# Loading the second x chunk ahead of Wk's first half, and projecting Q whole before K, in a graph attention kernel

**Profiler page.** The page is one execution under the profiler, slowest core; times in us unless marked ns, Lnnn a source line. Parts: engine busy times, 40 slices in busy tenths (PEclk is TensorE's granted clock), DMA queues, the critical chain, the costliest instruction groups (busy, mean ns, idle before and its releaser), DMA issues.

```text
span 106.7 us, 2354 instructions; the slowest of 8 cores (104.2 to 106.7 us)
## 1 busy us (share of the span) xinstructions
PE 95.9 (90%) x803; PEld 69.5 (65%) x803; DVE 82.0 (77%) x221; ACT 74.3 (70%) x182; POOL 30.5 (29%) x35
## 2 busy tenths in 40 slices
PE   5869768999899999999999999999999999999810
PEld 2225427889688888537997663797876638689600
DVE  1236399899899799587999791999999949949461
ACT  4210327999998998964999886899998567684000
POOL 2000470005950002921577000700000004699220
PEclk9995899999999999999999999999999999999985
DMA  2689618988785699940055860000000060000622
GB/s 52 151 220 318 228 48 201 205 177 270 170 207 125 164 351 290 264 117 0 0 124 121 201 151 0 3 6 0 0 0 0 6 197 3 0 6 0 194 101 98
DMA packets 9322, 12.72 MB, mean 119 GB/s; under 512 B 1120, under 2 KB 4704, under 8 KB 9312
## 3 DMA queue, kind: packets, MB, share of 16 engines
q1 hardware_dynamic: 9168, 12.46, 44.3%
q10 hardware_dynamic: 144, 0.13, 0.4%
HBM read 5.24 MB, written 1.05 MB: 59 GB/s over the span
## 4 chain that ended last, share of the span: by engine, by line
PE 71%; DVE 12%; DMA 5%; issue 5%; ACT 2%; SPq 1%; POOLq 1%; POOL 1%; DVEq 1%
PE tr_ps L319 23%; PE sc_ps L294 13%; PE av_ps L372 10%; PE work_ps L350 5%; PE work_ps L325 5%; DMA w_in<-in_L_gnn_Wk 5%; DVE probs L765 5%; DVE probs_t L780 3%; PE work_ps L363 3%; PE av_ps L399 2%; PE work_ps L336 2%; PE work_ps L338 2%; PE work_ps L340 2%; PE work_ps L422 1%; PE sc_ps L465 1%
## 5 line engine op out<-in xcount | busy, mean ns | idle before, releaser
L655 ACT ACTIVATE probs<-probs,row_min 128x512 f32<-128x512 f32 x64 | 46.1, 723 | 5.7 <-DVE row_min L765 5.6
L765 DVE CUSTOM_DVE_ANT_0 probs<-sc_ps,mask 128x512 f32<-128x512 f32 x63 | 42.3, 686 | 5.0 <-PE sc_ps L294 3.8
L319 PE MATMUL tr_ps<-ident,probs 128*128 128x128 f32 x256 | 38.7, 274 | 2.2 <-DVE probs_t L780 1.1
L319 PEld LDWEIGHTS tr_ps<-ident,probs 128*128 128x128 f32 x256 | 30.9, 140 | 9.0 <-DVE probs_t L780 2.4
L294 PE MATMUL sc_ps<-stacks 96*128 96x512 f32 x60 | 27.5, 458 | 0.0
L665 ACT COPY probs_t<-tr_ps 128x512 f32<-128x512 f32 x33 | 19.0, 579 | 6.4 <-PE tr_ps L319 6.0
L780 DVE COPY probs_t<-tr_ps 128x512 f32<-128x512 f32 x31 | 21.3, 686 | 1.4 <-PE tr_ps L319 1.4
L294 PEld LDWEIGHTS sc_ps<-stacks 96*128 96x128 f32 x60 | 11.3, 189 | 6.0 <-issue 4.8
L997 POOL TENSOR_SCALAR mask<-adj_in 128x512 bf16<-128x512 int32 x4 | 7.7, 1927 | 17.4 <-DMA adj_in<-in_adj 11.1
L655 ACT ACTIVATION_READ_ACCUMULATOR probs<-probs,row_min 128x1 f32 x64 | 12.4, 193 | 0.0
L372 PE MATMUL av_ps<-probs_t,v_sb 128*32 128x512 f32 x96 | 11.5, 596 | 0.0
(11 more groups left out here) (109 smaller groups left out, 128.5 us busy)
## 6 DMA issues: line engine op xcount, KB each, us to landing
stacks<-qk_parts SPq DMA_DIRECT2D x48, 128.0 KB, 2.5
xt_in<-in_x_t SPq DMA_DIRECT2D x4, 256.0 KB, 3.1
adj_in<-in_adj SPq DMA_DIRECT2D x4, 256.0 KB, 7.4
x_res<-in_x SPq DMA_DIRECT2D x2, 512.0 KB, 5.1
adj_in<-in_adj SPq DMA_DIRECT2D x1, 1024.0 KB, 8.9
out<-w_in SPq DMA_DIRECT2D x1, 512.0 KB, 3.4
out<-adj_in SPq DMA_DIRECT2D x3, 128.0 KB, 1.7
w_in<-in_L_gnn_Wq SPq DMA_DIRECT2D x2, 128.0 KB, 5.0
```

Of the source, the lines that this page charges most:

```text
L319: last = pe.transpose(tr_ps[:, s % 2, cols(m)], probs[:, s % SLOTS, cols(m)], ident[:])
L655: act.activation(probs[:, s % SLOTS, :], probs[:, s % SLOTS, :], ACT.Exp, bias=row_min[:, s:s + 1], scale=-1.0, accum_out=den[:, g, HG * t ...
L765: start_met(dve.tensor_tensor_reduce(probs[:, s % SLOTS, :], scored(b, s), mask[:, t, :], 1.0, 3.0e38, ALU.add, ALU.min, row_min[:, s:s + ...
```

**Old kernel.**

- time, median of 3 runs: 108.9 us (107.72 to 109.02)
- profiled execution: its time, span of its slowest core (core 4): 109.03 us, 106.7 us
- spans of the other cores: 104.2 to 105.4 us
- mean granted TensorE clock, core 4 / the others: 0.969 / 0.986 to 0.998
- busy on core 4: TensorE, VectorE, ScalarE, GpSimd: 95.9, 82.0, 74.3, 30.5 us
- chain that ended last, by engine: TensorE 71%, VectorE 12%, DMA 5%
- TensorE busy in 22 to 40, 40 to 60, 60 to 80, 95 to 107 us: 17.47 of 18, 20.00 of 20, 19.40 of 20, 6.27 of 12 us

**Reference program.**

```python
def heads(t): return t.reshape(b, n, 8, 32).transpose(0, 2, 1, 3)   # x: (16, 512, 256) f32, adj: (16, 512, 512) int32
q, k, v = heads(x @ Wq), heads(x @ Wk), heads(x @ Wv)
scores = einsum('bhnd,bhmd->bhnm', q, k) / sqrt(32)
attn = softmax(where(adj[:, None], scores, -inf), axis=-1)
out = einsum('bhnm,bhmd->bhnd', attn, v).transpose(0, 2, 1, 3).reshape(b, n, 256)
y = x + relu(out) @ Wo
result = (y - mean(y)) / sqrt(var(y) + 1e-5)          # over the last axis
```

**Patch.** The load of the second x chunk goes ahead of that of Wk's first half. Q of group 0 is projected with chunk 0, six zero-tile products follow, then chunk 1 of Q; after two more zero-tile products K follows with both chunks. Wq's second half is split after the first Q and K: its high part on ScalarE, its low part on VectorE behind the parts of Q and K. Most pieces of work between the steps of graph 0 move by one or two steps, in graph 1 most of the attention products of group 1 of graph 0 move from step 5 to step 3, and some pieces near the end move by one to five steps.

```diff
             load_w("q0", wq)
+            load_x(0, 1)
             load_w("k0", wk)
-            load_x(0, 1)
             load_w("q1", wq)
...
             project_qk_first(0, 0, work_ps[:, 1, :], (0,))
+            keep_busy(6)
+            project_qk_first(0, 0, work_ps[:, 1, :], (1,))
             keep_busy(2)
-            project_qk_first(1, 0, work_ps[:, 0, :], (0,))
-            keep_busy(3)
-            project_qk_first(0, 0, work_ps[:, 1, :], (1,))
-            project_qk_first(1, 0, work_ps[:, 0, :], (1,))
+            project_qk_first(1, 0, work_ps[:, 0, :])
             first_scores()
...
-                        if s == 0:
+                        if s == 1:
                             project_qk_first(1, 1, work_ps[:, 1, :], (1,))
-                        if s == 2:
+                        if s == 3:
                             pe.wait_ge(s_whi["v"], 1)
...
-                        if s == 5:
+                        if s == 3:
                             attend(0, 1, (1,))
-                        if s == 5:
+                        if s == 3:
                             attend(0, 1, (2,))
                         if s == 5:
                             attend(0, 1, (3,))
...
             act.copy(qk_parts[:, 0, HIGH[0], P:], work_ps[:, 1, P:]).then_inc(s_qkhi, 1)
+            act.wait_ge(s_w["q1"], 16)
+            act.activation(w_hi[:, 0, :, cols(1)], w_in[:, 0, :, cols(1)], ACT.Copy,
+                           scale=SCALE).then_inc(s_whi["q1"], 1)
...
             low_x(0)
-            split_w("k0", high=False)
             dve.wait_ge(s_x[1], 16)
             dve.tensor_copy(xt_hi[:, 0, 1, :], xt_in[:, 1, :]).then_inc(s_xhi, 1)
             low_x(1)
-            split_w("q1")
+            split_w("k0", high=False)
             dve.wait_ge(s_qk, 1)
...
                               qk_parts[:, 0, HIGH[0], P:].bitcast(F32), ALU.subtract).then_inc(s_qklo, 1)
+            split_w("q1", high=False)
             first_mask(0)
```

More of the change, by code:

```diff
@@ L507, in _ @@
                             project_v(0, 0, 0, 0)
-                        if s == 4:
+                        if s == 6:
                             project_v(0, 0, 0, 1)
-                        if s == 6:
+                        if s == 7:
                             pe.wait_ge(s_qklo, 4)
                             project_v(0, 1, 1, 0)
-                        if s == 7:
+                        if s == 9:
                             project_v(0, 1, 1, 1)
@@ L528, in _ @@
                             project_qk(1, 1, 0, work_ps[:, 1, :], (0,))
-                        if s == 14:
+                        if s == 15:
                             project_qk(1, 1, 0, work_ps[:, 1, :], (1,))
-                        if s == 16:
+                        if s == 17:
                             pe.wait_ge(s_qklo, 5)
@@ L536, in _ @@
                             project_qk(1, 0, 1, work_ps[:, 0, :], (1,))
-                        if s == 18:
+                        if s == 19:
                             pe.wait_ge(s_qklo, 6)
                             project_qk(1, 1, 1, work_ps[:, 1, :], (0,))
-                        if s == 19:
+                        if s == 21:
                             project_qk(1, 1, 1, work_ps[:, 1, :], (1,))
-                        if s == 22:
+                        if s == 23:
                             pe.wait_ge(s_qklo, 7)
                             spread_rden(0, 0)
-                        if s == 22:
+                        if s == 23:
                             copied(0, GS)
@@ L558, in _ @@
                             attend(0, 0, (3,))
-                        if s == 25:
+                        if s == 26:
                             pe.wait_ge(s_qklo, 8)
@@ L604, in _ @@
                             project_out_whole(3)
-                        if s == 22:
+                        if s == 24:
                             pe.wait_ge(s_z, 1)
                             spread_rden(1, 0)
-                        if s == 19:
+                        if s == 21:
                             copied(1, GS)
@@ L614, in _ @@
                             attend(1, 0, (0,))
-                        if s == 23:
+                        if s == 24:
                             attend(1, 0, (1,))
-                        if s == 23:
+                        if s == 24:
                             attend(1, 0, (2,))
-                        if s == 23:
+                        if s == 24:
                             attend(1, 0, (3,))
@@ L715, in _ @@
                             high_qk(0, 0, 1, work_ps[:, 0, :])
-                        if s == 3:
+                        if s == 6:
                             high_qk(0, 1, 1, work_ps[:, 1, :])
-                        if s == 7:
+                        if s == 11:
                             copy_v(0, 0, 0)
@@ L721, in _ @@
                             copy_v(0, 1, 1)
-                        if s == 14:
+                        if s == 16:
                             high_qk(1, 0, 0, work_ps[:, 0, :])
-                        if s == 16:
+                        if s == 18:
                             high_qk(1, 1, 0, work_ps[:, 1, :])
-                        if s == 20:
+                        if s == 22:
                             high_qk(1, 0, 1, work_ps[:, 0, :])
-                        if s == 24:
+                        if s == 25:
                             high_qk(1, 1, 1, work_ps[:, 1, :])
-                        if s == 24:
+                        if s == 25:
                             copy_rden(0, 0)
@@ L734, in _ @@
                     else:
-                        if s == 5:
+                        if s == 2:
                             copy_v(1, 1, 0)
-                        if s == 6:
+                        if s == 7:
                             copy_rden(0, 1)
-                        if s == 23:
+                        if s == 25:
                             copy_rden(1, 0)
+                        if s == 27:
+                            copy_part_rden(0)
                         if s == 29:
-                            copy_part_rden(0)
-                        if s == 30:
                             copy_part_rden(1)
@@ L920, in _ @@
                             low_qk(0, 0, 1, work_ps[:, 0, :])
-                        if s == 7:
+                        if s == 8:
                             low_qk(0, 1, 1, work_ps[:, 1, :])
-                        if s == 17:
+                        if s == 18:
                             low_qk(1, 0, 0, work_ps[:, 0, :])
-                        if s == 18:
+                        if s == 20:
                             low_qk(1, 1, 0, work_ps[:, 1, :])
-                        if s == 22:
+                        if s == 24:
                             low_qk(1, 0, 1, work_ps[:, 0, :])
+                        if s == 26:
+                            low_qk(1, 1, 1, work_ps[:, 1, :])
                         if s == 24:
-                            low_qk(1, 1, 1, work_ps[:, 1, :])
-                        if s == 21:
                             invert(0, 0)
@@ L945, in _ @@
                             add_residual(1)
-                        if s == 26:
+                        if s == 25:
                             node_stats(0)
                             node_stats(1)
-                        if s == 29:
+                        if s == 27:
                             node_stats(2)
-                        if s == 29:
+                        if s == 28:
                             node_stats(3)
@@ L956, in _ @@
                             node_mean_var()
-                        if s == 26:
+                        if s == 27:
                             invert_part(0)
-                        if s == 29:
+                        if s == 30:
                             invert_part(1)
```

**Estimate beforehand.** A load was taken to set the pace in the first 15 us, then TensorE almost throughout, with the slowest core setting the time. Gains of 0.5 and 0.4 us gave 108.9 - 0.9 = 108.0 us, range 106.6 to 109.5.

**After the run.** Run time went up by 1.8%.

The change makes the kernel slower: 110.61 us (109.85 to 114.08, 4 runs) against 108.96 us before, a ratio of 1.0176 with an interval from 1.0106 to 1.0247. Timed once more with the experiments, the changed kernel took 108.91 us, a ratio of 1.0119 (1.0028 to 1.0210). Executions in which one die was disturbed are left out of the ratios but not of the medians, so the reference's median there is 108.91 us too, while the executions of it that were compared took 107.26 to 108.80 us.

What follows compares the result with a forecast made beforehand.

Steps and rivals of the forecast that it cites:

- a start that would spare the slowest core 0.5 us: First 15 us, reordered loads, Q and K: slowest core goes from 106.7 to 106.2 us.
- the device time would follow the span of the slowest core: Whole program: its time is that of its slowest core, so 0.5 us less there is gained.
- The later K: Start, core that keeps its clock: K is copied near 10.4, 0.4 us later than before.
- the later split: Start: subtraction for Wq's second half, 0.43 us, now stands between K's parts and the first mask.
- the second x chunk, forecast near 6.9: Start, core 0: the chunk that came last, at 7.42, should land about 0.5 us sooner.
- The clock: Start, core 4: six zero-tile products bridge the wait, the clock holds, K is copied near 11.1 instead of 12.42.
- the slower outcome that was priced at about 109.7 us: Start: a core still meets a gap, all six K products at half clock, 0.8 us stay lost; slower by over 2% 0.13.
- The base of the gain: Slowest core before, core 4 at 106.7 us with half clock in the start, was to reach 106.2.
- The moves between the steps: After the start: splitting the second graph's burst of attention products feeds VectorE a little better, 0.4 us gained.

Runs made afterwards that it cites:

- the two versions of the changed kernel timed beside it: Changed kernel with Wq's second half split early on VectorE, 109.01 us; changed kernel with five more zero-tile products before the first exponential, 109.39 us.

**Why the prediction was wrong.**

It forecast 108.0 us from a start that would spare the slowest core 0.5 us and moves that would gain 0.4; the kernel takes 110.61 us, and 108.91 in a second comparison, 1.2 to 1.8% more than before.

- **The step that failed: the device time would follow the span of the slowest core.** The prediction had no term for what comes after that span, and the main cause of the loss is there. The changed kernel's TensorE program is six instructions longer (2360 recorded instructions for 2354, from three more zero-tile products), and on some cores one more 16 KB block of code is fetched after the last output has landed, near 109 us on the slowest core, for 0.9 us. The execution then ends 2.8 to 3.8 us behind its slowest span, where the kernel before ends 2.3 to 2.5 behind. With six wait instructions dropped that an earlier wait covers, and the work and its order unchanged, the fetch went, the execution ended 2.0 to 2.1 us behind the span, and the time was 107.94 us, a ratio of 1.0002 (0.9962 to 1.0043) to before, against 1.0119 (1.0028 to 1.0210) for the changed kernel beside it. The two intervals overlap a little; the times behind the span do not, except in one execution of four, with 2.08 us. With Wq's second half split early, the slowest spans were those of before (105.5 us on the mean against 105.4) and the kernel still had a ratio of 1.0097 (1.0054 to 1.0139): there the whole loss stood behind the span, 3.1 to 4.1 us. And over all nine traces the time behind the span is 3.05 to 3.77 us in the four with this fetch, and 2.06 to 2.42 in the five without.
- **The reverse, in part.** Six idle wait instructions added to the kernel with the old start raised its ratio from 0.9989 (0.9932 to 1.0047) to 1.0079 (1.0019 to 1.0138), two intervals that overlap a little, and five of the six executions compared ended 3.0 to 3.8 us behind the span. The one that was traced ended 2.42 us behind it and has no such fetch, so in the five the fetch is inferred.
- **What the fetch leaves open.** The length alone doesn't decide it: the kernel before with the new start alone has the same longer program, no such fetch in its trace, and ends 2.05 to 2.14 us behind its span. Which places of the matmuls and waits bring the fetch, and why only some cores have it, stays open. So does why the time behind the span is 2.0 to 2.1 us with the new start and 2.3 to 2.5 with the old, and why the fetch lengthens it by up to 2 us in some executions, when the block itself took 0.9 us on core 0 in one trace and 1.3 in the other.
- **Not all of the first loss is the fetch.** In the first comparison, of about 1.9 us, 0.7 to 1.4 us stand behind the span. The spans there were 106.8 to 107.2 us, about 1 us longer than in most executions of the second comparison (105.5 to 105.8); no run takes that part apart.
- **The later K, smaller than forecast, and the later split.** Q, two zero-tile products and K in one row were to put K's copy 0.4 us later on a core that keeps its clock, and the late split of Wq 0.43 more. Core 0 copied K at 10.74 instead of 9.99; the second x chunk, forecast near 6.9, was cast only from 7.16. But the median over the cores went from 10.28 to 10.55 in one trace and to 10.25 in the other. The first mask began 2.02 us behind K's copy on most cores instead of 1.69, so the late split cost 0.33. The median first exponential came 0.66 us later in one trace and 0.2 in the other.
- **What the new start costs by itself.** Put alone into the kernel before, it made the slowest spans 106.5 to 107.8 us, against 104.7 to 106.3, with no such fetch in its trace. The time rose by 0.65% (0.14 to 1.16%) by the ratio, and by 1.4% by the middles of the executions compared, 109.27 against 107.8. In the changed kernel without the fetch little of this is left: the spans are 0.5 us longer on the mean (105.9 against 105.4), and the time behind them is 0.3 us shorter, so the total is that of before.
- **The clock, right where it was looked for.** The six zero-tile products were to keep the slowest core from its half clock near 9 us, and no core had it there any more. So the slower outcome that was priced at about 109.7 us, all six K products at half clock, is not what happened, though the time came near it. What the prediction missed: the wait for the first exponential brought a half clock from 16 to 18 us on three of eight cores. It isn't the main cause: in the second trace of the changed kernel no core had it there and the loss stayed, and the kernel without the six waits had it on its slowest core (granted clock 0.54) and ran at before's time. What it costs by itself was not measured.
- **The base of the gain, one execution.** The slowest core was to fall from 106.7 to 106.2 us. But 106.7 was one execution with one core at half clock for a stretch; others of the kernel before had a slowest span of 104.7 to 106.4 us. There was less to gain than the one trace showed.
- **The moves between the steps** were to gain 0.4 us. With the old start they took 107.81 us, a ratio of 0.9989 (0.9932 to 1.0047): 0.4 us lies inside the interval, and no loss beyond 0.5%. Of the burst of attention products in the second graph, two of three pieces moved from step 5 to step 3. With the new start the moves may be worth more: without them the slowest spans were 106.5 to 107.8 us, and in the two versions of the changed kernel timed beside it, which have them, 104.6 to 106.1 and 105.6 to 107.0. Those versions differ in other ways too, so this is not shown.
- **The collision not foreseen.** The first mask, 1.35 us later on core 0, met GpSimd's split of Wv and took 1.49 us instead of 0.42; it was slowed on two of eight cores. The Trainium skill, page "GPSIMD Engine Reference", section "Specifications", says that GpSimd's SBUF interfaces are shared with VectorE, with contention for VectorE's instructions in a 2-port mode or with two SBUF inputs. The trace agrees in that the mask is slower beside GpSimd; in which mode it runs, no row here shows. No run isolates its price; it was there as well (0.95 us on the slowest core) in the kernel without the six waits, which ran at before's time.

The Trainium skill, page "Runtime: NRT & Kernel Launch", section "Instruction fetch mechanics", says that an engine's code is refilled in blocks of 16 KiB and that crossing one is mostly hidden. The trace agrees on the size: six blocks within the span, 0.10 MB together. What those six cost, no run here shows. The seventh stands behind the last output, and the changed kernel without it took 107.94 us instead of 108.91.

**What to carry to other kernels.**

Compare the device time with the slowest span before explaining a small loss by the schedule: where the difference between them grows, look at the fetches of code behind the last output. Filler such as zero-tile products that hides in a wait can still cost time, since it lengthens the program; here leaving out waits that an earlier wait covers paid for it. And take the base of a gain from several executions, not from one profile whose slowest core was at half clock for a stretch.

**What was not expected of the hardware.**

- Six TensorE instructions that only wait go with about 1% of the device time: ratios to before of 1.0002 without them and 1.0119 with them in the changed kernel, and of 1.0079 with them and 0.9989 without in the kernel with the old start.
- The fetch differs from core to core under the same program: it came on cores 0, 2 and 4 in one trace and on 0 and 6 in the other.
- A conversion of 128x512 integers to the mask took 0.42 us alone and up to 1.49 us beside GpSimd's subtraction of the same size.
